# Scan inputs made by TensorE in PSUM, and every second product with C on POOL

## The diff under test

B is turned to token-major form (BTOK) once per half, and a diagonal matrix of it is made for each state and each block of 128 tokens (DIAG, in BREP's place): on VectorE for the first half, on ScalarE for the later ones. For every unit TensorE transposes u (U) block by block, and ScalarE copies it to UT. The input of a scan is then eight matmuls of 128 columns, UT's block as weights and DIAG's as moving data, into PSUM in f32; PS0 and PS1 alternate. The scan reads it there. The products with C go to tiles of their own (HC) and are made by POOL for odd states, by VectorE for even ones. The sums of states stay in PS2, and all other TensorE jobs (step sizes, projections, transposes) share PS3 in one fixed order (JOB). The projections are split into parts of 4 to 6 matmuls between states, and the sum of a state runs LAG = 3 states behind.

```diff
@@ -181,25 +181,27 @@
         L = T // 2
         N = 16
         A = Map(nc, x_at, common)
-        BREP = A.tile("BREP", N * L, BF16)
+        DIAG = A.tile("DIAG", N * L, BF16)
         CREP = A.tile("CREP", N * L, BF16)
         XS = [A.tile("XS0", KT * L, BF16)]
         DT = [A.tile(f"DT{i}", L, BF16) for i in range(2)]
-        U = [A.tile(f"U{i}", L, BF16) for i in range(2)]
+        U = A.tile("U", L, BF16)
+        UT = [A.tile("UT0", L, BF16)]
         DA = [A.tile(f"DA{i}", L, BF16) for i in range(4)]
         M.top = hln_end
         XS.append(M.tile("XS1", KT * L, BF16))
-        DBX = [M.tile(f"DBX{i}", L, BF16) for i in range(3)]
-        H = [M.tile(f"H{i}", L, BF16) for i in range(3)]
+        UT.append(M.tile("UT1", L, BF16))
+        HC = [M.tile(f"HC{i}", L, BF16) for i in range(3)]
+        H = [M.tile(f"H{i}", L, BF16) for i in range(4)]
         SPL = M.tile("SPL", L, F32)
         SPR = M.tile("SPR", L, F32)
         XZB = M.tile("XZB", L + 4, F32)
         XC = M.tile("XC", L, F32)
-        XCT = M.tile("XCT", L, F32)
         ZT = M.tile("ZT", L, BF16)
         WIN = [M.tile(f"WIN{i}", KT * 128, BF16) for i in range(3)]
         XL = [M.tile(f"XL{i}", L, F32) for i in range(2)]
         DBC = [M.tile(f"DBC{i}", L, BF16, 64) for i in range(2)]
+        BTOK = [M.tile(f"BTOK{i}", KT * N, F32) for i in range(2)]
         ACOL = [M.tile(f"ACOL{i}", 128, F32) for i in range(2)]
         WCV = [M.tile(f"WCV{i}", 32, F32) for i in range(2)]
         MBC = [M.tile(f"MBC{i}", 3 * KT, F32) for i in range(2)]
...
+        LAG = 3
+        PY, PW = P2[2], P2[3]
+        PWB = PS[6][:, :].bitcast(BF16)
+        def on_pool(n):
+            return n % 2 == 1
...
+        def wait_projected(e, m):
+            if on_pool(m % N):
+                e.wait_ge(hc_p, count_before(m + 1, True))
+            else:
+                e.wait_ge(hc_v, count_before(m + 1, False))
...
+        JOB, WJ = {}, {}
+        for i in range(KT):
+            JOB["x", 0, i] = len(JOB)
+        for k in (("dbc", 0), ("bt", 0), ("dt", 0), ("ut", 0)):
+            JOB[k] = len(JOB)
+        for u in range(NU):
+            two = [("o",) + outs_in(u), ("o", outs_in(u)[0], outs_in(u)[1] + 1)] if outs_in(u) else []
+            two += [("x",) + xs_in(u), ("x", xs_in(u)[0], xs_in(u)[1] + 1)] if xs_in(u) else []
+            two += [("dbc", dbc_in(u)), ("bt", dbc_in(u))] if dbc_in(u) else []
+            if u + 1 < NU:
+                JOB["dt", u + 1] = len(JOB)
+            if two:
+                JOB[two[0]] = len(JOB)
+            if u + 1 < NU:
+                JOB["ut", u + 1] = len(JOB)
+            if two:
+                JOB[two[1]] = len(JOB)
+            JOB["z", u] = len(JOB)
+        for j in range(4):
+            JOB["o", 3, j] = len(JOB)
+        for k in JOB:
+            if k[0] in "xzo":
+                WJ[k] = len(WJ)
...
+            def project(m):
+                u, n = divmod(m, N)
+                c, dt = divmod(u, KT)
+                if dt == 0 and n % 4 == next(k for k in range(4) if on_pool(4 * (n // 4) + k)):
+                    g.wait_ge(c_in[n // 4], 16 * (c + 1))
+                g.wait_ge(sc_v, m + 1)
+                if m >= 3:
+                    g.wait_ge(y_mm, m - 2)
+                g.tensor_mul(HC[m % 3][:], H[m % 4][:], CREP[:, n * L:(n + 1) * L]).then_inc(hc_p, 1)
...
+            for u in range(NU):
+                c, dt = divmod(u, KT)
+                for n in range(N):
+                    if on_pool(n):
+                        project(u * N + n)
...
+            def b_by_token(c):
+                t.wait_ge(w_ev, JOB["bt", c])
+                for b in range(8):
+                    mm = t.transpose(PWB[:, b * 64:(b + 1) * 64], DBC[c % 2][:, b * 128:(b + 1) * 128], EYEB[0:64, 0:64])
+                mm.then_inc(w_mm, 1)
+            def u_by_token(u):
+                t.wait_ge(w_ev, JOB["ut", u])
+                t.wait_ge(dt_v, 2 * u + 2)
+                for b in range(8):
+                    mm = t.transpose(PWB[:, b * 128:(b + 1) * 128], U[:, b * 128:(b + 1) * 128], EYEB[:])
+                mm.then_inc(w_mm, 1)
+            def inject(m):
+                u, n = divmod(m, N)
+                c, dt = divmod(u, KT)
+                if n == 0:
+                    t.wait_ge(w_ev, JOB["ut", u] + 1)
+                if dt == 0:
+                    if c == 0:
+                        t.wait_ge(dg_v, n + 1)
+                    else:
+                        t.wait_ge(dg_s, N * (c - 1) + n + 1)
+                if m >= 2:
+                    t.wait_ge(sc_v, m - 1)
+                for b in range(8):
+                    o = (n * 8 + b) * 128
+                    mm = t.matmul(P2[m % 2][:, b * 128:(b + 1) * 128], UT[u % 2][:, b * 128:(b + 1) * 128],
+                                  DIAG[:, o:o + 128], start=True, stop=True)
+                mm.then_inc(bx_mm, 1)
+            def y_sum(m):
+                u, n = divmod(m, N)
+                if n == 0 and u >= 1:
+                    t.wait_ge(g_v, 2 * u)
+                wait_projected(t, m)
                 for half in range(2):
+                    mm = t.matmul(PY[:, half * QC:(half + 1) * QC], EYEB[:],
+                                  HC[m % 3][:, half * QC:(half + 1) * QC], start=(n == 0), stop=(n == N - 1))
                 mm.then_inc(y_mm, 1)
...
-                for n in range(N):
-                    if n == 1 and u + 1 < NU:
-                        dt_vroduct(u + 1)
-                    if c < 3 and 1 <= dt <= 4 and n in (2, 6):
-                        k = 0 if n == 2 else 1
-                        in_product(x_before(u) + k, u, o_before(u), c + 1)
-                    if c >= 1 and dt == 0 and n in (3, 5, 9, 11):
-                        j = (3, 5, 9, 11).index(n)
-                        out_product(x_before(u), u, o_before(u) + j, c - 1)
-                    if n == (13 if c >= 1 and dt == 0 else 10):
-                        in_product(x_before(u) + (2 if c < 3 and 1 <= dt <= 4 else 0), u, o_before(u + 1), c)
-                    if c < 3 and dt == 5 and n == 8:
-                        dbc_product(c + 1)
-                    y_sum(u, n)
+            inject(0)
+            for m in range(NU * N):
+                u, n = divmod(m, N)
+                if m + 1 < NU * N:
+                    inject(m + 1)
+                if n == 1 and u + 1 < NU:
+                    dt_product(u + 1)
+                if 3 <= n <= 6:
+                    part(u, 0, 4 * (n - 3), 4 * (n - 2))
+                if n == 8 and u + 1 < NU:
+                    u_by_token(u + 1)
+                if 9 <= n <= 11:
+                    part(u, 1, (0, 6, 11)[n - 9], (6, 11, 16)[n - 9])
+                if 13 <= n <= 15:
+                    in_product(("z", u), u // KT, (0, 6, 11)[n - 13], (6, 11, 16)[n - 13])
+                if m >= LAG:
+                    y_sum(m - LAG)
+            for m in range(NU * N - LAG, NU * N):
+                y_sum(m)
...
+            def bt_evict(c):
+                s.wait_ge(w_mm, JOB["bt", c] + 1)
+                if c >= 2:
+                    s.wait_ge(dg_s, N * (c - 1))
+                s.copy(BTOK[c % 2].rearrange("p (b n) -> p b n", b=8),
+                       PWB[:, 0:512].rearrange("p (b k) -> p b k", b=8)[:, :, 32:48]).then_inc(w_ev, 1)
+            def ut_evict(u):
+                s.wait_ge(w_mm, JOB["ut", u] + 1)
+                if u >= 2:
+                    s.wait_ge(bx_mm, N * (u - 1))
+                s.copy(UT[u % 2][:], PWB[:, :]).then_inc(w_ev, 1)
+            def diag(c, n):
+                s.wait_ge(w_ev, JOB["bt", c] + 1)
+                s.wait_ge(bx_mm, (8 * c - 1) * N + n + 1)
+                for b in range(8):
+                    o = (n * 8 + b) * 128
+                    d = s.activation(DIAG[:, o:o + 128], EYEB[:], AF.Identity, scale=BTOK[c % 2][:, b * N + n:b * N + n + 1])
+                d.then_inc(dg_s, 1)
...
                 for n in range(N):
-                    decay(u, n)
-                    if pre and n == 3:
-                        x_evict(use_x(u, 0), o_before(u), c + 1, 2 * (dt - 1))
-                    if n == 5 and u + 1 < NU:
+                    decay(u * N + n)
+                    if n == 2 and u >= 1:
+                        z_silu(u - 1)
+                        if xs_in(u - 1):
+                            x_silu(xs_in(u - 1)[0], xs_in(u - 1)[1] + 1)
+                    if n == 4 and u + 1 < NU:
                         softplus(u + 1)
-                    if pre and n == 8:
-                        x_evict(use_x(u, 1), o_before(u), c + 1, 2 * (dt - 1) + 1)
-                    if pre and n == 9:
-                        x_silu(c + 1, 2 * (dt - 1))
-                    if c < 3 and dt == 5 and n == 9:
-                        dbc_evict(c + 1)
-                    if c >= 1 and dt == 0 and n == 8:
-                        gelu(c - 1, 0)
-                        gelu(c - 1, 1)
-                    if n == 14:
-                        z_silu(u)
```

(201 more changed lines are left out.)

183 lines of the change are left out of this document (84 added, 99 removed).

## What the kernel has to compute

```python
h = _layernorm(x, ln_g, ln_b)            # 2048 tokens x 1024 per core
x, z = jnp.split(h @ Win, 2, axis=-1)    # 1024 channels each
x = silu(causal_conv4(x) + bconv)
dbc = x @ Wx                             # 32 for dt, 16 for B, 16 for C
dt = softplus(dbc[..., :32] @ Wdt + bdt)
dA = exp(dt[..., None] * A)              # 16 states per channel
dBx = dt[..., None] * Bm[:, :, None, :] * x[..., None]
def step(hc, ins):                       # scanned over the tokens
    hc = dA_t * hc + dBx_t
    y = jnp.einsum('bdn,bn->bd', hc, C_t)
y = (y + Dp * x) * silu(z)
out = y @ Wout                           # 512 per direction
```

## Baseline

| what | value |
|---|---|
| time, median of 3 runs | 4820.34 us (4816.73 to 4920.22) |
| the profiled execution | 4817.04 us |
| its span on the slowest core | 4815.1 us |
| busy share PE / PEld / DVE / ACT / POOL | 51% / 19% / 69% / 37% / 5% |
| 3200 to 3600 us: PE / DVE / ACT busy | 155.92 / 385.84 / 183.92 us of 400 |
| granted TensorE clock there | 0.61 of full speed |

### Its profile

How to read it: one execution, slowest core, us unless ns; L and a number is a source line. 1 busy time by engine, 2 the same in 40 slices (tenths; PEclk the granted TensorE clock), 3 DMA queues, 4 the chain that set the end, 5 groups by cost and what they waited for, 6 DMA issues and landing times.

```text
span 4815.1 us, 36527 instructions; the slowest of 8 cores (4792.4 to 4815.1 us)
## 1 busy us (share of the span) xinstructions
PE 2447.2 (51%) x8656; PEld 905.4 (19%) x8656; DVE 3308.3 (69%) x3755; ACT 1785.3 (37%) x2718; POOL 227.0 (5%) x253
## 2 busy tenths in 40 slices
PE   5368766835997881443334443343434333434227
PEld 2023333402443330111101110011101000112113
DVE  0527666565323457599999999989999999333672
ACT  3245555221121115345444444444444443223202
POOL 1000110030000004000000000000000000000000
PEclk9588888957999996666656665666656555655556
DMA  3402443193445654300003000310003000311001
GB/s 83 41 1 18 36 42 33 14 90 86 144 145 113 119 92 148 101 11 12 7 36 90 11 11 4 101 31 11 8 35 88 5 5 5 105 31 35 1 0 70
DMA packets 214111, 242.83 MB, mean 50 GB/s; under 512 B 146737, under 2 KB 146929, under 8 KB 207697
## 3 DMA queue, kind: packets, MB, share of 16 engines
q0 software_dynamic: 144592, 93.03, 14.7%
q1 hardware_dynamic: 69314, 147.48, 9.1%
HBM read 273.88 MB, written 57.16 MB: 69 GB/s over the span
## 4 chain that ended last, share of the span: by engine, by line
DVE 42%; PE 27%; issue 17%; ACT 6%; DMA 5%; DVEq 1%; POOL 0%; ACTq 0%; SPq 0%; POOLq 0%
DVE H L1519 21%; PE PS L564 3%; DVE DBX L1525 2%; PE PS L929 2%; PE PS L916 2%; PE PS L919 2%; DMA W2E<-L_ffn_w 2%; PE PS L1289 2%; DVE XC L1479 2%; DVE YLN L371 2%; PE PS L352 1%; DVE X L1011 1%; PE PS L1658 1%; PE PS L832 1%; PE PS L466 1%
## 5 line engine op out<-in xcount | busy, mean ns | idle before, releaser
L1330 PE MATMUL PS<-DBX,EYEB 128*128 128x512 bf16 x1024 | 461.9, 550 | 1255.9 <-DVE DBX L1525 1255.5
L1411 ACT ACTIVATE DA<-DT,ACOL 128x1024 bf16<-128x1024 bf16 x512 | 580.6, 1146 | 379.0 <-DVE H L1519 376.6
L1519 DVE TENSOR_TENSOR_SCAN H<-DA,ZEROB,DBX 128x1024 bf16<-128x1024 bf16 x256 | 600.1, 2344 | 33.3 <-ACT CARRY L1415 32.6
L1519 DVE TENSOR_TENSOR_SCAN H<-DA,CARRY,DBX 128x1024 bf16<-128x1024 bf16 x256 | 600.2, 2344 | 19.0 <-ACT DA L1411 18.4
L1289 PE MATMUL PS<-HLN,WIN 128*128 128x512 bf16 x1024 | 322.9, 485 | 127.3 <-DMA WXB<-L_attn_m_Wx 99.9
L1330 PEld LDWEIGHTS PS<-DBX,EYEB 128*128 128x128 bf16 x1024 | 72.8, 102 | 1611.2 <-issue 1597.3
L1525 DVE TENSOR_TENSOR DBX<-H,CREP 128x1024 bf16<-128x1024 bf16 x512 | 349.7, 683 | 0.1
L1507 DVE TENSOR_TENSOR DBX<-U,BREP 128x1024 bf16<-128x1024 bf16 x512 | 341.0, 666 | 6.8 <-DMA CREP<-bc_rows 3.6
L564 PE MATMUL PS<-ZLN,WHD 128*128 128x512 bf16 x768 | 198.4, 415 | 3.0 <-ACT ZLN L497 3.0
L1289 PEld LDWEIGHTS PS<-HLN,WIN 128*128 128x128 bf16 x1024 | 123.7, 122 | 336.7 <-issue 282.4
L916 PE MATMUL PS<-YLN,SW1H 128*128 128x512 bf16 x512 | 122.4, 382 | 98.1 <-DVE YLN L371 94.9
(11 more groups left out here) (254 smaller groups left out, 4332.6 us busy)
## 6 DMA issues: line engine op xcount, KB each, us to landing
WIN<-wmsc SPq DMA_DIRECT2D x80, 256.0 KB, 2.7
SW1H<-wfsc SPq DMA_DIRECT2D x64, 256.0 KB, 2.7
SW3H<-wfsc SPq DMA_DIRECT2D x64, 256.0 KB, 3.0
SW2C<-wfsc SPq DMA_DIRECT2D x32, 512.0 KB, 5.2
W1E<-L_ffn_w POOLq DMA_DIRECT2D x8, 2048.0 KB, 25.3
W2E<-L_ffn_w POOLq DMA_DIRECT2D x8, 2048.0 KB, 16.3
BREP<-bc_rows SPq DMA_DIRECT2D x16, 1024.0 KB, 5.9
CREP<-bc_rows SPq DMA_DIRECT2D x16, 1024.0 KB, 8.0
```

Source lines behind the costliest of these rows:

```text
L1330: mm = t.matmul(P2[u % 2][:, half * QC:(half + 1) * QC], EYEB[:], DBX[m % 3][:, half * QC:(half + 1) * QC], start=(n == 0), stop=(n == N - 1))
L1411: s.activation(DA[m % 4][:], DT[u % 2][:], AF.Exp, scale=ACOL[c // 2][:, dt * N + n:dt * N + n + 1]).then_inc(da_ok, 1)
L1519: v.tensor_tensor_scan(H[m % 3][:], DA[m % 4][:], DBX[m % 3][:], ZEROB[:, 0:1] if c % 2 == 0 else CARRY[:, k:k + 1], ALU.mult, ALU.add).th ...
```

## Forecast, written ahead of the run

The prediction took the scan stage to be bound by VectorE. Its sum was 4820 - 516 (work off VectorE) + 100 (TensorE stalls) + 40 (waiting for POOL), about 4440 us, range 4300 to 4650.

## Measured

Change in run time: -8.1%.

| | before | changed |
|---|---|---|
| median of the runs | 4849.07 us (4816.73 to 4920.22, 4 runs) | 4481.94 us (4442.62 to 4527.97, 4 runs) |
| ratio | 1 | 0.9194, 95% interval 0.9088 to 0.9301 |
| span of the core read here | 4815.1 us | 4446.7 us |
| first scan to last residual of the scan stage | 2021.6 to 4155.9 us | 2017.6 to 3781.1 us |

The changed kernel is 8% faster: the runs that the ratio rests on took 4442.62, 4448.36 and 4454.42 us. The middle one lies 372 us, 7.7%, under the 4820.34 us of before; the ratio is a little larger because one run of before took 4877.79 us.

What follows compares the result with a forecast made beforehand.

Steps and rivals of the forecast that it cites:

- The 516 us off VectorE: Scan stage: removing 512 products u times B (341 us) and 256 products with C (175 us) from VectorE saves 516 us.
- The 100 us of stalls by in-order TensorE: Scan stage: in-order TensorE with two input buffers stalls VectorE where projections come in between, estimated at 100 us.
- 0.9 to 1.8 us for eight matmuls of 128 columns: Scan inputs on TensorE: eight products per state take 0.9 us at the earlier pace, up to twice that at low clock.
- The rival that POOL and VectorE exclude each other: Scan stage: 56 VectorE step sizes and convolutions wait up to 2.9 us for POOL, 160 us, 40 counted; chance 0.3.
- The other side, 128-column products at 303 ns each that make TensorE the limit: Scan stage: eight products take 2.4 us, TensorE needs 4.0 to 4.6 us per state; total about 4900 us.
- an estimate of 2.9 us: POOL's product with C: about 2.9 us for 1024 elements, once per two states of some 6.4 us; it fits.

## Review

### Why the prediction was right, and which terms were mis-sized

**The cause.** The scan stage is bound by VectorE, and the change takes work off it that lay on the path: VectorE's spacing per state falls from 3.45 to 2.54 us, 466 us over 512 states. Nearly all of the net gain is the scan inputs' move to TensorE: with that half of the change alone (all products with C on VectorE) the kernel took 4475.57 us, ratio 0.9251, against 0.9194 for the whole change. POOL's half frees about 154 us of VectorE's time (256 x (2 x 2.84 - 5.08), with 2.84 us a state where VectorE makes all products), but POOL's products hold up VectorE's other work by about 100 us: with POOL's products cut to 8 tokens and everything else left alone the kernel took 4346 to 4355 us, where the changed kernel took 4443 to 4454. Against the version with all products on VectorE, VectorE's operations are 114 us longer and scans wait 13 us more (14.1 against 0.9 us), which leaves 27 us of the 154. Measured from the first scan to the last, POOL brings 20 to 26 us. In whole times it is near the noise: one run of the changed kernel took 4473 us, as long as that version.

**The 516 us off VectorE: right in kind, 50 us too large.** The forecast took them off for all products u times B and half of the products with C, as count times mean. The means overlap: the next operation starts about 0.08 us before the last one ends, so a product with a mean of 0.67 us is worth 0.60 us. Measured from start to start it is 466 us.

**The 100 us of stalls by in-order TensorE: wrong.** The forecast added them because projections come between the input matmuls. Scans waited 14 us in all, less than the 52 us before, when they waited for ScalarE's DA and carries. Even with every input made twice (620 us of busy time in the input matmuls where it was 402) the kernel was only 31 us longer. The estimate took 0.9 to 1.8 us for eight matmuls of 128 columns; they took 402 / 512 = 0.8 us a state, and the granted clock (3200 to 3600 us) rose from 0.61 to 0.76 as TensorE got more to do. Its older work became shorter with it: the sums over states fell from 462 to 383 us, and to 344 us with the inputs made twice, at a clock of 0.88.

**The rival that POOL and VectorE exclude each other, counted with 40 us of 160: it is what happened, at about 100 us.** The rival was that step sizes and convolutions cannot run while POOL multiplies. VectorE's operations with two inputs in SBUF grew (step sizes 1217 to 1758 and 692 to 1502 ns, products with C 683 to 741, convolution steps 1284 to 1423), and so did the convolution's first step, 748 to 2145 ns, which has a single tensor input; scans, with an input in PSUM, did not (2336 ns for the 183 that started beside a product of POOL, 2325 for those that met none; the gates, with an input in PSUM as well, never met one). It is one whole wait or none: of the 32 operations that make u, the 15 that started while a product of POOL was at work each ended 0.55 us after it and took 2.28 to 2.64 us, and the other 17 kept their 0.69 us. With POOL's products cut short all of them were back at their old lengths, u within 50 ns. The Trainium skill, page SBUF — State Buffer, section "Who interferes with whom", states that a VectorE instruction with two SBUF inputs contends with a GpSimd instruction that reads SBUF, while one with at most one SBUF input outside the two-port modes does not; the trace agrees, 1502 against 692 ns for u and 2336 against 2325 ns for a scan. The first convolution step fits the Trainium skill's page VectorE: DVE Perf Modes, section "Mode 2×_2P — use both read ports for one tensor", by which a tensor-scalar operation can stream one tensor through both ports; here it took 748 ns for 1024 f32 elements alone and 2.61 us in the 18 of 24 cases in which a product of POOL had started before it.

**A term that was left out.** Making the first diagonals costs VectorE 128 operations: 22 us without POOL's products, 25 us with these cut short, 31 us beside them in full.

**The sum.** 466 off by spacing, 38 by shorter waits before scans, less about 108 of waiting for POOL and 25 for the diagonals, is about 371 us; the spans differ by 368. The forecast was 376 us. The mechanism was right: VectorE sets the end, and most of the work taken off it came back as time. That the number fits within 5 us is luck, because the errors of its terms cancel: 50 us too much for the work removed, 68 too little for POOL and 25 for the diagonals not counted, against 100 us of stalls that did not come and 38 us of older waits that went.

**The other side, 128-column products at 303 ns each that make TensorE the limit, did not occur.** 303 ns was the mean of overlapping instructions; the pace was busy time by count, 0.1 us, as in the trace of before (29.8 us for 256).

**What made POOL usable is the input's place.** When the scan read its second input from SBUF instead of PSUM, with TensorE and POOL working as before, scans went from 2.33 to about 2.98 us on average and the kernel to 4779 us (one run). That is 300 us longer than with no product on POOL. Whether the products could be placed so that they meet no other two-input operation was not tried.

### What to carry to other kernels

Price an operation on the bounding engine by the distance between starts in the timeline, not by its mean length, which overlaps with its neighbours. Before giving POOL a share of VectorE's work, list VectorE's operations by where their inputs lie: here those with two inputs in SBUF, and the convolution's single-input step on f32, waited for a product of POOL that had started before them, and an input that another engine could leave in PSUM took the scan out of that list. The mean of such an operation hides this, so look at its shortest and longest case. The move to idle TensorE brought some 345 us for 402 us of input matmuls, the move to POOL 20 to 26 us for 581 us of POOL's time.

### What was unexpected of the hardware

- A scan over 1024 tokens between two products took 2342 ns with one input in PSUM in f32 (all products on VectorE) and 2344 ns with both in SBUF in bf16 (the kernel before): the place of the input cost nothing by itself.
- POOL took 2271 ns for a product of 1024 bf16 elements; the only row of before, 1462 ns for 512 f32 elements, had led to an estimate of 2.9 us. The Trainium skill, page GPSIMD Engine Reference, section "3.1 Elementwise — side-by-side cycle accounting", has about 2.6 cycles an element at 1.2 GHz for a two-input operation, an estimate of 2.2 us for 1024, and the trace agrees within 5% (2115 ns for the shortest product; the mean includes products that started just behind an operation of VectorE, one of 2.55 us among them).
- Where TensorE had more to do, its older instructions became faster (the sums over states 550, 463 and 421 ns on average): the granted clock from 3200 to 3600 us was 0.61 before, 0.76 changed and 0.88 with the inputs made twice. Eight input matmuls took 0.61 us in some states and 1.01 us in others that lie 2 us further on; the granted clock was 1.00 during the first of these two lines and 0.50 during the second, the two levels of 2.4 and 1.2 GHz:

```profile
2137.54 0.61 PE L1415 MATMUL PS<-DIAG,UT 128*128 128x128 bf16 x8 [1.80 <-DVE H L1655]
...
2139.78 1.01 PE L1415 MATMUL PS<-DIAG,UT 128*128 128x128 bf16 x8 [0.56 <-DVE H L1655]
```
